# GNN layers on one core: the high one-hots of the src histogram are made by GpSimd instead of VectorE

### What does this kernel compute?

```python
h = jnp.maximum(_layernorm(x, axis=-1), 0.0)
x = x + _L0_gnn_ref(h, edge_weight, edge_index)     # segment_sum of weighted differences over src
...
x = x + _L1_gnn_ref(...)                            # attention, softmax over the edges of one src
...
x = x + _L2_gnn_ref(...)                            # segment_max of an edge MLP over dst
...
x = x + _L3_gnn_ref(h, src, dst)                    # segment_sum over dst, scaled by both degrees
```

### Which lines change?

GpSimd makes the 392 high one-hots of the first histogram in a stretch of its own, between its iota and its first gather. VectorE makes the low ones only. The digits are copied once as float32 into two scratch tiles instead of 28 at a time, and the loop of 14 turns of 28 keys is unrolled on all three engines. TensorE waits for both one-hots of a key. The second histogram is as before.

```diff
 (GpSimd, after its iota)
+            pool.wait_ge(hi_keys, 1)
+            for g in range(T):
+                if g >= 4:
+                    pool.wait_ge(hist_free, g - 3)
+                nc.gpsimd.tensor_scalar(hot_hi[g % 4][:, :], iota_row[:, 0:2 * P], div_q[:, g:g + 1], None,
+                                        ALU.is_equal).then_inc(hi_hot, 1)
+            pool.sem_inc(hi_made, 1)
...
 (TensorE)
-            count_keys(TURNS, 2 * C)
+            clear_counts()
+            for g in range(T):
+                pe.wait_ge(hist_hot, g + 1)
+                pe.wait_ge(hi_hot, g + 1)
+                for q in range(2):
+                    t = nc.tensor.matmul(J_ps[q][:, 0:LO2], hot_hi[g % 4][:, q * P:(q + 1) * P],
+                                         hot_lo[g % 4][:, :], start=False, stop=True, skip_group_check=True)
+                t.then_inc(hist_free, 1)
+            pe.sem_inc(hist_hot, -T)
+            pe.sem_inc(hi_hot, -T)
+            offsets()
...
 (VectorE)
-            dve.sem_inc(hist_free, 4)
-            with dve.Fori(0, TURNS) as i:
-                make_hots(hiS, loS, i * (2 * C), 2 * C, 0)
-                dve.sem_inc(hist_free, -2 * C)
-                chain_end()
-            dve.wait_ge(hist_free, 4)
+            link(v.tensor_scalar(div_q, hiS[:, 0:T], 1.0, None, ALU.mult))
+            link(v.tensor_scalar(div_r, loS[:, 0:T], 1.0, None, ALU.mult))
+            dve.sem_inc(hi_keys, 1)
+            for g in range(T):
+                if g >= 4:
+                    dve.wait_ge(hist_free, g - 3)
+                v.tensor_scalar(hot_lo[g % 4][:, :], iota_row[:, 0:LO2], div_r[:, g:g + 1], None,
+                                ALU.is_equal).then_inc(hist_hot, 1)
+            v.drain()
+            dve.wait_ge(hist_free, T)
+            dve.wait_ge(hi_made, 1)
+            dve.sem_inc(hist_free, 4 - T)
+            chain_end()
```

More of the change, by code:

```diff
@@ L303, in build_gnn @@
         x_half_in, x_half_used, x_copied_all = sem("x_half_in"), sem("x_half_used"), sem("x_copied_all")
+        hi_keys, hi_hot, hi_made = sem("hi_keys"), sem("hi_hot"), sem("hi_made")
         codes_ready, codes_stored, aug_ready, aug_stored, nodes_init = (
@@ L861, in clear_counts, with offsets @@
                                      skip_group_check=True)
+            def offsets():
+                take(pe, totals_ready)
+                nc.tensor.matmul(y_ps[:, 0:1], before32[:, :], total[:, :], start=True, stop=True).then_inc(offset_ready, 1)
             def count_keys(turns, n):
@@ L872, in count_keys @@
                     pe.sem_inc(hist_hot, -n)
-                take(pe, totals_ready)
-                nc.tensor.matmul(y_ps[:, 0:1], before32[:, :], total[:, :], start=True, stop=True).then_inc(offset_ready, 1)
-            count_keys(TURNS, 2 * C)
+                offsets()
[9 more added lines that the diff above has]
+            pe.sem_inc(hi_hot, -T)
+            offsets()
             pe.wait_ge(consts_load, 16 * 11)
```

### What does the profiler show before the change?

One profiled execution on the slowest core, in us unless ns is written; L12 is line 12 of the kernel. 1 busy time (PEld: TensorE's weight loads), 2 busy tenths in 40 slices (PEclk: granted clock), 3 DMA queues, 4 the chain that ended last, 5 costly groups with the idle time before them and its releaser, 6 DMA issues. The chain is left out here.

```text
span 4837.4 us, 41854 instructions
## 1 busy us (share of the span) xinstructions
PE 1517.9 (31%) x10560; PEld 1149.6 (24%) x10560; DVE 2969.1 (61%) x7494; ACT 766.1 (16%) x1449; POOL 3282.2 (68%) x3172
## 2 busy tenths in 40 slices
PE   7735513546545540000004445336555000000000
PEld 2212202545545540000003444224443000000000
DVE  8947745888888887995446242157775888860000
ACT  1001112323323320000001111024443000000000
POOL 0067776777777771887762777777775777747777
PEclk9967756878878875555555555566665555555555
DMA  6121141111111112000000000012111111110000
GB/s 247 45 96 26 28 144 38 42 39 41 42 39 42 41 35 123 11 12 13 13 12 10 25 24 24 24 42 56 54 52 46 54 58 57 55 37 13 13 13 12
DMA packets 151641, 216.98 MB, mean 45 GB/s; under 512 B 56970, under 2 KB 129554, under 8 KB 149394
## 3 DMA queue, kind: packets, MB, share of 16 engines
q1 hardware_dynamic: 46770, 147.28, 8.7%
q0 software_dynamic: 100672, 54.93, 6.6%
q10 hardware_dynamic: 4032, 12.85, 0.7%
HBM read 119.83 MB, written 111.05 MB: 48 GB/s over the span
## 5 line engine op out<-in xcount | busy, mean ns | idle before, releaser
L384 POOL DMA_INDIRECT XS<-x_table,idx_i x784 | 882.1, 1125 | 355.1 <-issue 236.0
L384 POOL DMA_INDIRECT got<-x_table,dst_i x392 | 383.8, 979 | 379.2 <-DMA x_table<-XS 247.9
L387 POOL DMA_INDIRECT x_table<-put,row_i x392 | 407.5, 1040 | 221.9 <-issue 123.3
L384 POOL DMA_INDIRECT XS<-x2s_table,kept x392 | 412.8, 1053 | 124.3 <-issue 124.3
L387 POOL DMA_INDIRECT out_dram<-XS,kept x392 | 379.8, 969 | 168.7 <-issue 127.2
L384 POOL DMA_INDIRECT got<-aug_table,src_i x392 | 395.8, 1010 | 134.8 <-issue 119.2
L387 POOL DMA_INDIRECT pay_table<-put,XS x392 | 405.0, 1033 | 119.5 <-issue 119.5
L796 PE MATMUL carry_ps<-ident,ends 128*32 128x128 f32 x8 | 3.0, 371 | 1435.2 <-PEq L344 1435.2
L869 PE MATMUL J_ps<-hot_lo,hot_hi 128*128 128x392 f16 x1584 | 362.9, 367 | 245.5 <-DVE hot_lo L1288 245.5
L796 PEld LDWEIGHTS carry_ps<-ident,ends 128*32 128x32 f32 x8 | 0.8, 102 | 1436.1 <-issue 1436.1
L901 PE MATMUL J_ps<-XS 128*128 128x196 f16 x1584 | 184.5, 280 | 435.1 <-PEq L344 434.7
(11 more groups left out here) (375 smaller groups left out, 4878.6 us busy)
## 6 DMA issues: line engine op xcount, KB each, us to landing
XS<-key_rows SPq DMA_DIRECT2D x99, 256.0 KB
x_table<-XS SPq DMA_DIRECT2D x1, 14112.0 KB, 34.9
aug_table<-XS SPq DMA_DIRECT2D x1, 14112.0 KB, 38.2
HD<-in_x_dram SPq DMA_DIRECT2D x2, 6272.0 KB, 22.0
x_table<-in_x_dram SPq DMA_DIRECT2D x1, 12544.0 KB, 54.4
XS<-x_table,idx_i POOLq DMA_INDIRECT x784, 2.4
XS<-x_table SPq DMA_DIRECT2D x28, 448.0 KB, 3.2
out_dram<-XS ACTq DMA_DIRECT2D x28, 448.0 KB, 2.6
```

The costliest lines, as they stand in the source:

```text
L384: return pool.indirect_dma_start(dest, None, table, bass.IndirectOffsetOnAxis(ap=rows, axis=0))
L387: return pool.indirect_dma_start(table, bass.IndirectOffsetOnAxis(ap=rows, axis=0), data, None)
```

### What were the times without the change?

| | |
|---|---|
| time, median of 3 (lowest to highest) | 4844.37 us (4843.0 to 4847.21) |
| the profiled execution: time, span | 4839.16 us, 4837.4 us |
| mean granted TensorE clock | 0.62 |
| busy, share of the span: GpSimd (POOL) | 3282.2 us, 68% |
| VectorE (DVE) | 2969.1 us, 61% |
| TensorE (PE) | 1517.9 us, 31% |
| ScalarE (ACT) | 766.1 us, 16% |
| granted TensorE clock, 29 to 220 us | 1.00 to 0.99 |

### What happened to the run time?

The edit cost 3.6% of the run time.

| | before | after |
|---|---|---|
| time, median of 4 | 4845.24 us | 5019.4 us (5014.97 to 5025.44) |
| ratio to before, 95% interval | | 1.036 [1.0347, 1.0373] |
| span of the profiled execution | 4837.4 us | 5013.2 us |
| first histogram, first one-hot to the copy of the counts | 29.4 to 215.8 us | 30.1 to 384.1 us |
| first gather of GpSimd | 264.19 us | 433.40 us |

The account below looks back on a forecast made before the run. GpSimd's comparison was to bound the first histogram: 0.45 us plus 0.2 us of disturbance, 0.65 us a key, 255 us for 392, 69 more than before; 4844 + 69 = 4913 us, 8 times in 10 between 4835 and 4995.

Parts of the forecast that it names:

- the term for GpSimd's comparison: First histogram: GpSimd's comparison of 256 elements, taken as the new limit, costs 0.45 us a key.
- The lower bound: GpSimd's comparison: a pure write of 504 elements took 0.51 us, so 256 want at least 0.26.
- the upper one: GpSimd's comparison: a select over 128 elements took 0.28 us, so 0.57 for 256, if all per element.
- The disturbance of 0.2 us: First histogram: 0.2 us a key added for VectorE and GpSimd operations side by side, as if taking turns.
- VectorE was the limit before: First histogram before: VectorE makes both one-hots and sets the pace, 0.475 us a key, 186 us for 392.
- TensorE did not become one: First histogram: TensorE's two matmuls a key fitted the old pace, so no new limit above 0.43 us.
- the length of the histogram went to the end nearly one for one: After the histogram: GpSimd paces the rest, so a change of its length reaches the kernel's end one for one.
- The way to a faster kernel: First histogram: no disturbance and a 0.38 us comparison give 149 us, kernel about 4807 us; faster had chance 0.16.

### Why the prediction of 4913 us was wrong

The direction was right, the size was not: 174 us slower where 69 were forecast, and 5019 us lies above the range that ended at 4995.

**The main cause.** A comparison of 256 elements costs GpSimd 0.90 us, and GpSimd then sets the pace of the histogram: 392 x 0.90 = 352 us in place of the 186 us that VectorE took for both one-hots with its loop. GpSimd had no idle time from its first comparison to its last. Measured by itself, with VectorE waiting, the comparison took 0.899 us at 256 elements and 0.577 at 128; with GpSimd's comparisons in the kernel after cut to 128 elements, and the other half of each high one-hot made by VectorE, the histogram fell to 0.58 us a key and the kernel to 4883 us.

**The step that failed** is the term for GpSimd's comparison. The prediction set it to 0.45 us, between 0.26 and 0.57. The lower bound came from a pure write, the upper one from a select over 128 elements (0.28 us), doubled. The comparison is not priced like that select: it takes 0.577 us at 128 elements, twice as much, and follows 0.26 us plus 2.5 ns an element at 128, 256 and 512. The bound was no bound, as another kind of instruction stood in for the one that was to be priced. Over 392 keys the 0.45 us that were missing are 176 us. Neither the fp16 type nor the comparison was the reason; a multiplication and float32 took 0.90 us too. The Trainium skill, "GPSIMD Engine Reference", section 3.1, has a best case of 769 ns for 512 elements, in a tight loop unrolled by four; here a comparison of 512 took 1537 ns, and the measurement decides.

**The disturbance of 0.2 us** on top of it, as if the two engines took turns, was wrong as well, in who pays. One behind the other, GpSimd's comparisons took 0.898 us with VectorE making low one-hots all the while, and 0.899 with VectorE waiting. It is VectorE that is held up: its low one-hot went from 0.23 us apart to 0.45. In the kernel after, VectorE has the room for that, as it idles for 193 of the 354 us. So the 0.2 us, 78 us over 392 keys, were not in the pace of the histogram, and by being too much they hid a part of the 176 us that the comparison was short. GpSimd does lose something where it starts after a wait beside a working VectorE: a single comparison then took 1.09 to 1.16 us, and 0.94 with VectorE idle; in the kernel after that is hardly more than the first one, as the mean there is 0.92.

The 0.2 us were read off one iota (an instruction that writes counting numbers) that took 1.94 ns an element beside VectorE. That iota writes one column of a table with 36 columns; two others, which write their elements one behind another, took 0.55 us for 512 and 0.45 for 392, about 1.1 ns an element, with only short fills running on VectorE. So its slowness need not come from VectorE, and no run separates the two. What the trace of the kernel before did show at that moment is the effect on VectorE: its cast beside the iota took 1.72 us, and a cast of the same shape with nothing running on GpSimd took 0.36 (start us, us, engine, instruction):

```profile
7.48 0.36 DVE L1211 CAST tab<-dst_i 128x392 f32<-128x392 int32 x1 [0.26 <-DVEq L1010]
...
14.72 1.52 POOL L408 IOTA XS<- 128x784 f32 x1 [7.71 <-DVEq L1237]
14.74 1.72 DVE L1268 CAST keyS<-src_i 128x392 f32<-128x392 int32 x1 [4.26 <-issue]
```

The Trainium skill, "SBUF — State Buffer", section "Who interferes with whom", says that of a VectorE instruction in a two-port mode and a GpSimd instruction the one that issues first holds the shared ports for its whole length, and the other waits fully. The cast looks like that, as it ended 0.22 us after the iota; the low one-hots do not, as two of them were made in each comparison of 0.898 us. Whether either of them runs in a two-port mode no run here shows.

**What a smaller share cost.** In the kernel where GpSimd makes only every fourth high one-hot, with two buffers for them, VectorE paid 0.34 us for each and the kernel took 4842 us, no faster than before. The kernel that is unrolled in the same way and leaves GpSimd out took 4824.5 us, 16 us less than the kernel before; so even a quarter of the high one-hots on GpSimd cost about 16 us.

**What held.** VectorE was the limit before, TensorE did not become one (even in the fastest of these kernels, the unrolled one, its weight loads waited 133 us for low one-hots), and the length of the histogram went to the end nearly one for one: the first gather came 169 us later and the kernel ended 174 us later; with both one-hots on VectorE but unrolled, the first gather came 16 us earlier and the kernel ended 16 us earlier. The 5 us that the kernel after lost beyond its 169 were not looked into; one group of gathers late in the kernel shows 10 us more busy time, and repeated runs of the kernel before differ by 8 us.

**The way to a faster kernel** that the prediction named needed a comparison of 0.38 us and no disturbance. Neither was there. The unrolled order with the digits copied once, which the prediction did not price by itself, saves 16 us (4824.5 against 4840.9), and the move to GpSimd buries that: from the unrolled kernel to the kernel after, the histogram grows from 169 to 354 us, by 185.

### What carries over to other kernels?

An idle engine is worth its price per instruction and nothing more: price the very instruction, at its size, on the engine that is to run it, as a row of another instruction can be off by two. Before work goes to GpSimd from VectorE, add what VectorE loses beside it: here 0.34 us for each comparison of 256 elements, against 0.20 us that VectorE would need to make the one-hot itself. That was measured with a quarter of the one-hots on GpSimd. If the 0.34 us hold for other shares, which is an estimate, none of them pays while VectorE is the limit.

### What did the runs show of the hardware?

- GpSimd's `tensor_scalar`, one behind the other, from start to start: 0.577, 0.899 and 1.537 us for 128, 256 and 512 elements a partition; the same for fp16 and float32, is_equal and mult; 0.81 us at 256 with a constant for the scalar column. VectorE's, of fp16, was 0.20 us apart at 256 and 0.23 at 392.
- VectorE is slowed by GpSimd's `tensor_scalar`: 0.45 against 0.23 us for a low one-hot, two for each of GpSimd's comparisons of 256. GpSimd is not slowed by VectorE's in an unbroken row (0.898 against 0.899 us), but a single one, begun after a wait, took 1.09 to 1.16 us beside VectorE and 0.94 without.
- A VectorE cast of 128x392 from int32 to float32 took 1.72 us beside a GpSimd iota of 1.52 us, and 0.36 us without.
- The granted clock of TensorE fell in the slow histogram, with keys 0.90 us apart; the kernel after, in stretches from 29, 120 and 220 us (columns: us; busy us of PE, PEld, which is TensorE's weight load, DVE, ACT and POOL, with counts; granted clock; DMA share; GB/s):

```profile
29.00:120.00 91.00, 64.92 (x198) 13.15 (x198) 41.56 (x105) 21.32 (x2) 89.88 (x100) 0.78 0.69 254
120.00:220.00 100.00, 76.63 (x224) 14.83 (x222) 45.96 (x112) 0.00 (x0) 100.00 (x112) 0.69 0.00 0
220.00:390.00 170.00, 118.65 (x368) 24.67 (x367) 75.87 (x185) 0.00 (x0) 162.91 (x182) 0.74 0.00 0
```

A share below 1.00 is a mixture of the levels 2.4 and 1.2 GHz. With keys 0.58 us apart, in the kernel where GpSimd made half of each high one-hot, it stayed at 1.00. The lower clock cost next to nothing here, as GpSimd, which set the pace, had no idle time.
